# Row position 4 of a Winograd convolution, transformed along columns too

### What does this kernel compute?

```python
# x: (1, 256, 96, 96)
def _L1_conv_ref(x, weight_matrix):
    ...
    w = weight_matrix.reshape(c_in, kh, kw, c_out).transpose(3, 0, 1, 2)
    out = jax.lax.conv_general_dilated(x, w, window_strides=STRIDE, padding=[(PADDING[0], PADDING[0]), (PADDING[1], PADDING[1])], dimension_numbers=('NCHW', 'OIHW', 'NCHW'))
    return out
...
# --- layer 0 (conv_preact) ---
x = x + _L0_conv_ref(_gn(x), L0_conv_Wq, L0_conv_bq, L0_conv_Wk, L0_conv_bk, L0_conv_Wv, L0_conv_bv)
# --- layer 1 (conv_preact) ---
x = x + _L1_conv_ref(_gn(x), L1_conv_weight_matrix)
```

### What was edited?

Row position 4 is no longer multiplied per chunk with three column taps. For both chunks of a pair its rows are kept in a buffer (the nested rows), transformed along columns by VectorE into four column positions of half the width, and multiplied without taps: 12 matmuls of 384 columns for each column position of the pair. A pair has fourteen items in place of twelve, the column positions placed between the positions of the second chunk. GpSimd and ScalarE prepare the transformed column taps at the start of the convolution; the products go to banks 6 and 7 and are added to every other column of output row 0 of each group of four. The loops over chunks are gone: all items are written out. The last stores are divided differently.

```diff
+CPAIRS = CCH // 2
+COLS = 2
+PAIR_ITEMS = ((0, 0), (0, 1), (0, 2), (0, 3), (0, 5), (1, 0), (COLS, 0), (1, 1), (COLS, 1), (1, 2), (COLS, 2), (1, 3),
+              (COLS, 3), (1, 5))
+ITEMS = tuple((i, h, p) for i in range(CPAIRS) for h, p in PAIR_ITEMS)
+BANK = {0: 0, 1: 2, 2: 4, 3: 0, 5: 2}
+ROW_ADDS = {0: 0, 1: 8, 2: 0, 3: 8, 5: 2}
+COL_ADDS = (2, 4, 4, 2)
+
+
+def conv_counts():
+
+    item, turn, nested, added, adds, turns = {}, {}, {}, {}, 0, 0
+    for r, (i, h, p) in enumerate(ITEMS):
+        item[i, h, p] = r
+        if (h, p) in ((0, 5), (1, 0)):
+            turns += 1
+            nested[2 * i + h] = turns
+        turns += 1
+        turn[r] = turns
+        adds += COL_ADDS[p] if h == COLS else ROW_ADDS[p]
+        added[r] = adds
+    return item, turn, nested, added
...
+        def bank(r, m):
+            i, h, p = ITEMS[r]
+            return psum[:, (6 if h == COLS else BANK[p]) + m, 0:TR * W]
+
+        def product(r, m):
+            return bank(r, m).rearrange("p (t w) -> p t w", w=W)
+
+        def nest_weight(k, col, part):
+            if col == 2:
+                return diff_w[:, k, part]
+            return u_w[:, 3 * k + (0, 1, 1, 2)[col], 4, part]
...
-            def next_rows(c, last=False):
-                act.wait_ge(s_vt, POS * c)
+            def next_rows(c):
+                act.wait_ge(s_vt, TURN[ITEM[(c - 1) // 2, (c - 1) % 2, 5]])
                 act.activation(xc[:, 0:2], xc[:, CR:XR], ACT.Copy).then_inc(s_halo, 1)
                 act.wait_ge(s_halo, c + 1)
+                last = c == CCH - 1
                 if last:
                     act.activation(xc[:, XR - 1], zeros[:, :, :], ACT.Copy).then_inc(s_halo, 1)
                 rows(c, 2, CR - 1 if last else CR)
 
...
+            def nest_weights(k):
+                act.wait_ge(s_tap_sum, 3 * k + 3)
+                act.activation(taps[:, 1:3], taps[:, 1:3], ACT.Copy, scale=0.5).then_inc(s_tap_half, 1)
+                act.wait_ge(s_tap_half, k + 1)
+                for col in (1, 2):
+                    act.activation(nest_weight(k, col, 0), taps[:, 3 - col], ACT.Copy).then_inc(s_tap_hi, 1)
 
             act.activation(xc[:, 0], zeros[:, :, :], ACT.Copy).then_inc(s_halo, 1)
             rows(0, 1, XR - 1, (0,))
-            hi(0, 1, True)
-            conv_copies(0, first=True)
-            with act.Fori(1, CCH - 2) as i:
-                conv_copies(i)
-            conv_copies(CCH - 2, before_last=True)
-            conv_copies(CCH - 1, last=True)
+            hi(1)
+            for r in range(len(ITEMS)):
+                if r and ITEMS[r - 1][1] != COLS and ITEMS[r - 1][2] in (1, 3):
+                    copy_product(r - 1)
+                if r + 2 < len(ITEMS):
+                    hi(r + 2)
+                if r in (4, 6):
+                    nest_weights((r - 4) // 2)
+                if r + 3 < len(ITEMS) and ITEMS[r + 3][1:] in ((0, 5), (1, 5)):
+                    c = 2 * ITEMS[r + 3][0] + ITEMS[r + 3][1] + 1
+                    if c < CCH:
+                        next_rows(c)
...
+            def bank_free(r, m):
+                i, h, p = ITEMS[r]
+                c = 2 * i + h
+                if h == COLS:
+                    if r > PAIR_ITEMS.index((COLS, 0)):
+                        before = ITEM[(i, h, p - 1) if p else (i - 1, h, 3)]
+                        pe.wait_ge(s_y, ADDED[before])
+                elif p == 3:
+                    pe.wait_ge(s_sd, 8 * c + 3 + m)
+                elif p == 5:
+                    pe.wait_ge(s_e, 4 * c + m + 1)
+                elif c > 0 and p == 0:
+                    pe.wait_ge(s_e, 4 * c - 1 + m)
+                elif c > 0 and p == 1:
+                    pe.wait_ge(s_y, ADDED[ITEM[(c - 1) // 2, (c - 1) % 2, 5]] - 1 + m)
+                elif c > 0:
+                    pe.wait_ge(s_sd, 8 * c - 1 + m)
...
+            def columns(r):
+                i, h, col = ITEMS[r]
+                for m in range(HALVES):
+                    bank_free(r, m)
+                    for k in range(HALVES):
+                        for j, (wl, vl) in enumerate(((0, 0), (0, 1), (1, 0))):
+                            last = pe.matmul(bank(r, m), nest_weight(k, col, wl)[:, m * P:(m + 1) * P],
+                                             v_ring[:, r % VS, vl].rearrange("p t k w -> p (t k) w")[
+                                                 :, k * TR:(k + 1) * TR, 1:W + 1],
+                                             start=k == 0 and j == 0, stop=k == HALVES - 1 and j == 2)
+                    last.then_inc(s_m, 1)
...
+            for r in range(1, len(ITEMS)):
+                pe.wait_ge(s_lo, r + 1)
+                if ITEMS[r][1] != COLS:
+                    position(r)
+                else:
+                    if ITEMS[r] == (0, COLS, 1):
+                        pe.wait_ge(s_tap_lo, 2 * HALVES)
+                    columns(r)
...
+            def nested_rows(c):
+                d = rows_of_chunk()
+                t1, tiles = t_buf[:, 0], slice(c % 2 * TR, c % 2 * TR + TR)
+                dve.wait_ge(s_xc, 2 * c + 1)
+                dve.wait_ge(s_vt, turns[0])
+                if c == 0:
+                    dve.wait_ge(s_pads, 2)
+                t_step(dve.scalar_tensor_tensor(t1, d[2], -5.0, d[4], ALU.mult, ALU.add))
+                dve.wait_ge(s_t, t_ops[0])
+                for k in range(HALVES):
+                    half = slice(k * W, (k + 1) * W)
+                    ins = dve.scalar_tensor_tensor(nest_rows[:, k, tiles, 1:W + 1], d[0][:, :, half], 4.0, t1[:, :, half],
+                                                   ALU.mult, ALU.add)
+                    if k == 0:
+                        t_step(ins)
+                turned(ins)
+
+            def transform(r):
+                i, h, p = ITEMS[r]
+                c = 2 * i + h
+                v, t1, t2 = v_buf[:, r % 2], t_buf[:, 0], t_buf[:, 1]
+                if (h, p) in ((0, 5), (1, 0)):
+                    nested_rows(c)
+                if h == COLS:
+                    col_transform(r, p)
+                    return
+                d = rows_of_chunk()
...
+            def col_transform(r, col):
+                lhs, rhs, op = ((0, 2, ALU.subtract), (1, 2, ALU.add), (2, 1, ALU.subtract), (3, 1, ALU.subtract))[col]
+
+                def at(d):
+                    return nest_rows[:, :, :, d:d + W - 1:2].rearrange("p k t q -> p (k t) q")
+
+                dve.wait_ge(s_vt, NESTED[2 * ITEMS[r][0] + 1])
+                dve.wait_ge(s_lo, r - 1)
+                turned(dve.tensor_tensor(v_buf[:, r % 2].rearrange("p t (n q) -> p (t n) q", q=W // 2), at(lhs), at(rhs), op))
...
+            def add_columns(i, m, odd, r, factor):
+                dst = value[:, m, 2 * i * CW:2 * (i + 1) * CW].rearrange(
+                    "p (t j q e) -> p t j q e", t=2 * TR, j=WT, e=2)[:, :, 0, :, odd]
+                dve.scalar_tensor_tensor(dst, bank(r, m).rearrange("p (t q) -> p t q", t=2 * TR), factor, dst,
+                                         ALU.mult, ALU.add).then_inc(s_y, 1)
...
+            def add_products(r):
+                i, h, p = ITEMS[r]
+                for m in range(HALVES):
+                    dve.wait_ge(s_m, 2 * r + m + 1)
+                    dve.wait_ge(s_y, ADDED[r - 1])
+                    if h != COLS:
+                        add(2 * i + h, m, 3, product(r, m), 1.0)
                     else:
...
-                        split(i + 1, p + 2 - POS)
+                        for odd in ((0,), (0, 1), (0, 1), (1,))[p]:
...
+            def conv_step(r):
+                if r + 3 < len(ITEMS):
+                    transform(r + 3)
+                i, h, p = ITEMS[r - 1] if r else (0, 0, 0)
+                paired = h != COLS and p in (1, 3)
+                if paired:
+                    sums_and_differences(r - 1)
+                elif h == COLS or p == 5:
+                    add_products(r - 1)
+                if r + 2 < len(ITEMS):
+                    split(r + 2)
+                if paired:
+                    add_rows(r - 1)
 ```

More of the change, by code:

```diff
@@ L97 @@
 VS = 3
-YS = 20
+CPAIRS = CCH // 2
[18 more added lines that the diff above has]
+    return item, turn, nested, added
+ITEM, TURN, NESTED, ADDED = conv_counts()
 def frequency_tables():
@@ L161, in past @@
     return not isinstance(value, int) or value > 0
[L164 to L179, removed]
 def build(nc, x, wqT, bq, wvT, bv, wconv, forward, inverse, consts, out):
@@ L266, in build @@
         sum_b = sb("sum_b", [P, HALVES, TR, W])
+        nest_rows = sb("nest_rows", [P, HALVES, 2 * TR, W + 2])
+        diff_w = sb("diff_w", [P, HALVES, 2, C], F32R)
+        taps = sb("taps", [P, 3, C])
         psum = ctx.enter_context(nc.psum_tensor("psum", [P, 8, CHUNK], F32))
@@ L322, in build @@
             "first_bias", "first_hi_half", "first_v_half", "first_lo_half"))
+        s_taps, s_tap_sum, s_tap_half, s_tap_hi, s_tap_lo, s_pads = (sem(n) for n in (
```

(173 more changed lines are left out.)

61 lines of the change are left out of this document (14 added, 47 removed).

### What did one profiled run look like?

The page is one execution under the profiler, slowest core; times in us unless marked ns, Lnnn a source line. Parts: engine busy times, 40 slices in busy tenths (PEclk is TensorE's granted clock), DMA queues, the critical chain, the costliest instruction groups (busy, mean ns, idle before and its releaser), DMA issues.

```text
span 471.1 us, 6475 instructions
## 1 busy us (share of the span) xinstructions
PE 427.4 (91%) x2222; PEld 365.7 (78%) x2222; DVE 372.8 (79%) x613; ACT 218.0 (46%) x306; POOL 115.0 (24%) x148
## 2 busy tenths in 40 slices
PE   0299999998999999993399999999999999999997
PEld 0154444775778777772399999999999999999997
DVE  5879997973679999998799967885894986786653
ACT  1445777956789888873225115114311411520210
POOL 1126200004398898899200000000000000000000
PEclk9999999999999999997589999999999999999999
DMA  8960300134268887986000030020003003003004
GB/s 332 414 266 0 75 1 1 42 94 117 52 119 174 152 157 159 176 159 133 1 1 0 1 134 2 2 122 11 0 0 134 0 0 134 0 0 134 0 0 134
DMA packets 16279, 40.44 MB, mean 86 GB/s; under 512 B 2435, under 2 KB 10246, under 8 KB 16134
## 3 DMA queue, kind: packets, MB, share of 16 engines
q0 software_dynamic: 8400, 15.34, 16.9%
q1 hardware_dynamic: 7862, 24.89, 13.8%
HBM read 30.79 MB, written 9.44 MB: 85 GB/s over the span
## 4 chain that ended last, share of the span: by engine, by line
PE 68%; DVE 10%; ACT 10%; issue 4%; DMA 4%; POOL 1%; SPq 1%; DVEq 1%; ACTq 0%; POOLq 0%
PE psum L931 48%; PE psum L780 10%; DVE scratch L1094 4%; ACT scratch L604 3%; DMA xn<-x 3%; ACT scratch L598 2%; PE psum L757 2%; ACT psum L595 2%; PE psum L904 2%; PE psum L745 2%; PE psum L765 2%; DVE stats L1128 2%; DMA table_ring<-inverse 1%; DVE column_max L1112 1%; ACT u_w L607 1%
## 5 line engine op out<-in xcount | busy, mean ns | idle before, releaser
L931 PE MATMUL psum<-v_ring,u_w 128*128 128x384 f32 x1260 | 226.5, 342 | 0.0
L931 PEld LDWEIGHTS psum<-v_ring,u_w 128*128 128x128 f32 x1260 | 226.3, 188 | 0.0
L696 ACT ACTIVATE v_ring<-v_buf 128x768 fp32r<-128x768 f32 x35 | 29.6, 847 | 103.0 <-PE psum L931 95.3
L857 PE MATMUL psum<-wq_sb,scratch 128*128 128x256 f32 x288 | 72.7, 383 | 0.4 <-ACT scratch L604 0.4
L857 PEld LDWEIGHTS psum<-wq_sb,scratch 128*128 128x128 f32 x288 | 49.5, 190 | 12.7 <-ACT scratch L604 1.3
L1206 DVE TENSOR_TENSOR v_ring<-v_buf,v_ring 128x768 fp32r<-128x768 f32 x35 | 33.4, 955 | 21.2 <-ACT v_ring L696 21.2
L780 PE MATMUL psum<-xn,scratch 128*128 128x512 f32 x104 | 48.0, 622 | 2.1 <-DVE scratch L981 2.1
L780 PEld LDWEIGHTS psum<-xn,scratch 128*128 128x128 f32 x104 | 20.5, 199 | 27.6 <-issue 25.0
L1014 DVE TENSOR_REDUCE ext<-scratch 128x1 f32<-128x1536 f32 x24 | 40.1, 1743 | 0.0
L703 ACT ACTIVATE odd_b<-psum 128x384 f32<-128x384 f32 x24 | 11.8, 492 | 59.3 <-PE psum L931 59.3
L1094 DVE TENSOR_TENSOR scratch<-scratch,psum 128x768 f32<-128x768 f32 x24 | 22.8, 951 | 17.4 <-ACT scratch L598 12.8
(11 more groups left out here) (124 smaller groups left out, 581.9 us busy)
## 6 DMA issues: line engine op xcount, KB each, us to landing
xn<-x SPq DMA_DIRECT2D x12, 768.0 KB, 12.0
value<-x POOLq DMA_DIRECT2D x21, 384.0 KB, 5.5
out<-value SPq DMA_DIRECT2D x5, 1536.0 KB, 5.2
table_ring<-inverse POOLq DMA_DIRECT2D x24, 288.0 KB, 5.5
region_w<-wconv SPq DMA_DIRECT2D x6, 384.0 KB, 3.2
region_w<-forward SPq DMA_DIRECT2D x1, 1728.0 KB, 19.7
scratch<-x SPq DMA_DIRECT2D x3, 384.0 KB, 4.8
out<-value SPq DMA_DIRECT2D x2, 576.0 KB, 3.5
```

The costliest lines, as they stand in the source:

```text
L696: act.activation(split_part(p, 0), transformed(p), ACT.Copy).then_inc(s_hi, 1)
L857: pe.matmul(query_ps[:, d], fq[:, j, a, d * P:(d + 1) * P], wq_sb[:, a, :], start=a == 0, stop=False)
L931: last = pe.matmul(product(p, m).rearrange("p t w -> p (t w)"), u_w[:, n, p, wl, m * P:(m + 1) * P], v_ring[:, p % VS, vl, :, n // 3, n % ...
```

### How fast was the old version?

| | |
|---|---|
| time, median of 3 runs | 472.08 us (471.94 to 472.97) |
| the profiled execution's own time | 472.89 us |
| its span in the trace | 471.1 us |
| TensorE matmul busy | 427.4 us, 91% |
| VectorE busy | 372.8 us, 79% |
| ScalarE busy | 218.0 us, 46% |
| mean granted TensorE clock | 0.977 of full speed |
| share of the chain that ended last, by engine | PE 68%, DVE 10%, ACT 10% |

### What happened to the run time?

Slower: a run takes 2.3% more time than it did.

The changed kernel took 483.31 us (median, 482.40 to 484.16) against 472.01 us for the kernel before (four runs, the three that the prediction had among them): ratio 1.0229, 95% interval 1.0212 to 1.0246. Its profiled execution took 482.56 us with a span of 480.6 us, 9.5 us longer than the span before.

What follows compares the result with a forecast made beforehand. TensorE's matmuls were taken to bound the convolution. From 472.1 us, 12.9 us of matmuls leave, and stalls of 4.4 us in the first pair and 12.4 us at two pair boundaries come: 476.0 us, range 469.0 to 481.0.

Steps and rivals of the forecast that it cites:

- The main cause: At all five chunk boundaries VectorE's transform of new rows waits about 4 us for ScalarE's refill, 0.51 + 3.23 us.
- The matmuls saved: TensorE's convolution has 1224 matmuls instead of 1296; 72 at 0.180 us each, 12.9 us, leave the path.
- The added work on VectorE: Four column transforms, two splits and eight adds more, about 10 us per pair, most in the second chunk.
- would just fit: In a pair's second chunk, about 41 us of VectorE work against 41 us of matmuls, but for the next chunk's rows.
- The path from pair to pair: Second chunk's position 1 to next pair's position 3: 51.4 us against 45.2 us of matmuls, 6.2 us stall at two boundaries.
- 472.1 - 12.9 + 4.4 + 12.4: Whole kernel: time before, less matmuls saved, plus the first pair's wait and stalls at two pair boundaries; 476.0 us.
- the first stall: In the first pair, TensorE's wait before position 3, for a bank that late sums and differences free, costs 4.4 us.
- The way to the other side: VectorE catches up across a pair; first stall and about 2 us per boundary remain, 468 us; faster by over 0.2%: 0.17.

### Why the direction was right and the time too short

The forecast was slower, 476.0 us, within 469 to 481. The kernel took 483.31 us: the direction held, the size did not.

**The main cause** was forecast and is shown. ScalarE refills the one buffer of rows in 3.8 us after a chunk's last transform. Without row position 4, that transform comes one item earlier, and the sums, differences and adds that used to fill the refill's time come after the first transform of the new rows. VectorE waited 3.0 us there at each of five boundaries, where about 4 was forecast, and TensorE behind it. With the refill and that transform alone put later, all work kept, the kernel took 466.6 us, 16.7 us less than the changed kernel and 6.0 us less than the 472.6 us that the kernel before took beside it; VectorE's waits for the refill fell from 15.1 to 2.0 us and TensorE's waits from 13.3 to 2.9 us, and the granted clock was 1.00 from 240 to 459 us.

**The matmuls saved**: 72 at 0.180 us, 12.9 us. Right; with the refill and the transform put later the convolution took 227.1 us from its first matmul to its last add, against 236.1 us before, so 9.0 us of them show.

**The added work on VectorE** (column transforms, splits, adds), forecast as about 10 us per pair, "would just fit". Right: VectorE was busy for 68.3 us per pair, against twice 30.0 us per chunk before, and in the better order for 69.0 us of 74.7 us. It is what leaves no room to win a wait back. With the column adds cut to one element, and the refill left uncovered, the kernel took 473.5 us.

**The path from pair to pair**, forecast as 51.4 us from one pair's position 1 in the second chunk to the next pair's position 3, measured 50.7 us. The stall was expected at position 3 alone; most of it came earlier, in front of the third and fourth column position, whose banks wait for column adds. The waits at the two boundaries, 3.4 and 3.6 us, and the slow matmuls that went with them, lie on the same path, so its length was right. In part that is luck: each of the two refills on it cost VectorE 3.0 us and not about 4, so other work on it, for which the prediction gives no items, must have made up for that.

**The step that failed** is the sum, "472.1 - 12.9 + 4.4 + 12.4", where a stall was charged at its own length and the end of the kernel at nothing. It has a growth of 3.9 us; the span of the profiled execution grew by 9.5 us. (The medians are 11.3 us apart; no trace shows where the other 1.8 us lie.) Most of the 5.6 us that it lacked:

- The end: from the last add to the end of the span 5.1 us, against 2.5 us before, 2.5 us more by the unrounded times. Rows 1 and 2 of the last chunk and row 0 of the last two are ready only in the last 3.4 us before the last add's end, and the last two stores stand behind them. Without these four stores the end was 2.5 us again and the kernel took 479.9 us.
- The clock behind the first stall: 108 matmuls took 21.46 us, 2.0 us more than at 0.180 us each, at a mean granted clock of 0.90. The clock had fallen to 0.50 during the stall and stood there until 263.8 us, 4.1 us into these matmuls.
- The first stall: forecast 4.4 us, measured 5.6 us. GpSimd's sums of the column taps slowed two VectorE operations on the path from 0.96 to 1.52 and 1.32 us. With the taps loaded later these two took 0.96 us each again, the matmuls behind the stall began 0.9 us earlier, and the stall was 4.34 us; the rest of that difference is TensorE, which came to the wait 0.3 us later in that execution. So the match with 4.4 us is partly luck.
- In the last pair, where no refill is left, a wait of 0.87 us for column adds in front of the third column position.

These come to 2.5 + 2.0 + 1.2 + 0.9 = 6.6 us. Against them stand the two paths from pair to pair, together 1.3 us shorter than forecast, and the start: the convolution began 0.1 us earlier, and its first 36 matmuls took 8.5 us in place of 9.0, at a mean granted clock of 0.75 in place of 0.69. That leaves 4.7 us; the last 0.9 us are spread over the convolution, and no run shows a cause for them.

**The way to the other side** that was named, VectorE catching up across a pair, did not come. Nothing on the way from one pair to the next gives VectorE time: it was busy for 43.6 us of 50.7 us, and of the rest 6.0 us were the waits for two refills.

No cost of the written-out loops shows: the kernel before with only its loops over chunks written out took 472.55 us, ratio 0.9995 (0.9985 to 1.0005).

### What carries over to other kernels?

When work is taken from the engine that bounds a stage, look at what its time had been hiding: a refill of a single buffer is free only while the helper engines have other work between the last use of the old rows and the first of the new. Put the work that frees the bounding engine's buffers ahead of anything that waits for a refill, on the helper that issues it and on the one that refills. Charge a stall with the slow matmuls behind it, and look at what the last store now has to wait behind.

### What did the runs show of the hardware?

GpSimd slowed VectorE only in some forms. Beside GpSimd's tensor additions, VectorE operations with two inputs in SBUF became slow. The changed kernel's timeline at its second block of taps:

```profile
276.33 3.32 POOL L572 TENSOR_TENSOR taps<-taps 128x256 f32<-128x256 f32 x3 [3.60 <-DMA taps<-wconv]
276.75 1.01 DVE L1332 SCALAR_TENSOR_TENSOR value<-psum,value 128x384 f32<-128x384 f32 x2
277.68 1.37 DVE L1327 TENSOR_TENSOR v_ring<-v_buf,v_ring 128x768 fp32r<-128x768 f32 x1
278.98 1.49 DVE L1298 TENSOR_TENSOR t_buf<-xc 128x768 f32<-128x768 f32 x1
```

The two adds with a product from PSUM took their usual 1.01 us; the split and the transform, both inputs in SBUF, took 1.37 and 1.49 us in place of 0.95. By the Trainium skill, "SBUF — State Buffer", section "SBUF: two separate sides", VectorE and GpSimd share one pair of ports, for which a VectorE operation with two SBUF inputs contends with a GpSimd operation that reads SBUF, and the one that comes second waits. These rows agree on which operations are slowed.

A short wait of TensorE cost more than its length. Two waits of 2.4 us were followed by twelve matmuls that took 3.38 and 3.73 us, where the same twelve took 2.31 us in the last pair:

```profile
310.62 3.38 PE L998 MATMUL psum<-v_ring,u_w 128*128 128x384 f32 x12 [2.42 <-DVE value L1337]
...
389.62 3.73 PE L998 MATMUL psum<-v_ring,u_w 128*128 128x384 f32 x12 [2.39 <-DVE value L1337]
...
466.12 2.31 PE L998 MATMUL psum<-v_ring,u_w 128*128 128x384 f32 x12
```

The window around the first of them (us, busy time and instructions of each engine, granted clock, DMA share):

```profile
308.21:318.29 10.08, 7.67 (x34) 7.70 (x35) 9.98 (x19) 2.10 (x3) 0.00 (x0) 0.83 0.00 0
```

The granted clock was 0.83 there on average: it was 0.50, which is 1.2 GHz, from 311.7 to 315.0 us, though the matmuls ran again from 310.62 us. Around the second wait it was 0.50 from 390.2 to 393.5 us. It was 1.00 from 340.52 to 360.16 us, where no wait stood ahead. The Trainium skill, "TensorE: Matmul & The Clock Gate", Part 1, describes a clock, halved or full, that is set by how busy the array has been of late. The fall behind these waits agrees with it.
